# Two low parts moved out of the convolution's front, projections in a row, one Silu for four gates

**Trace summary.** The page is one execution under the profiler, slowest core; times in us unless marked ns, Lnnn a source line. Parts: engine busy times, 40 slices in busy tenths (PEclk is TensorE's granted clock), DMA queues, the critical chain, the costliest instruction groups (busy, mean ns, idle before and its releaser), DMA issues.

```text
span 191.5 us, 3693 instructions; the slowest of 8 cores (190.5 to 191.5 us)
## 1 busy us (share of the span) xinstructions
PE 177.0 (92%) x1315; PEld 156.2 (82%) x1315; DVE 151.3 (79%) x348; ACT 118.9 (62%) x258; POOL 65.1 (34%) x73
## 2 busy tenths in 40 slices
PE   7999999979889899999999899899999899999993
PEld 7888666557778699968946788899999698999993
DVE  1768679276969877978897999999999777999841
ACT  2464887993757635541478889997850069867330
POOL 4370356581210200003110399899995110000000
PEclk9999999999999999999999999999999999999999
DMA  6999999995000000000000600000515991000000
GB/s 143 244 328 322 315 327 330 348 329 207 2 0 3 0 0 0 3 0 0 2 0 2 216 7 2 3 2 0 179 71 187 285 298 57 0 3 0 0 0 27
DMA packets 5089, 20.31 MB, mean 106 GB/s; under 512 B 960, under 2 KB 1616, under 8 KB 3408
## 3 DMA queue, kind: packets, MB, share of 16 engines
q1 hardware_dynamic: 5072, 20.08, 33.2%
HBM read 19.94 MB, written 0.14 MB: 105 GB/s over the span
## 4 chain that ended last, share of the span: by engine, by line
PE 61%; DVE 23%; ACT 8%; issue 4%; POOL 2%; DVEq 0%; POOLq 0%; ACTq 0%
PE m_y L1391 6%; PE m_u L1376 5%; PE a_m L113 4%; ACT m_decay L1523 3%; DVE m_conv L1595 3%; PE a_m L438 2%; PE a_scoresT L426 2%; PE e_out L1762 2%; DVE s_won L1072 2%; PE e_turned L1803 2%; PE e_out L1764 2%; PE e_out L1763 2%; PE s_gate_up L1019 2%; PE e_gate L1764 2%; PE e_gate L1763 2%
## 5 line engine op out<-in xcount | busy, mean ns | idle before, releaser
L1646 DVE TENSOR_TENSOR_SCAN m_h<-m_decay,m_u 128x256 f32<-128x256 f32 x64 | 37.7, 662 | 0.8 <-ACT m_decay L1523 0.6
L1523 ACT ACTIVATE m_decay<-m_deltaT,m_A 128x256 f32<-128x256 f32 x64 | 26.9, 500 | 1.5 <-DVE m_h L1646 1.4
L221 DVE TENSOR_TENSOR experts_low<-experts,experts_high 128x768 fp32r<-128x768 f32 (+1 forms) x26 | 22.7, 900 | 0.0
L214 ACT ACTIVATE experts_high<-experts 128x768 fp32r<-128x768 f32 (+1 forms) x30 | 22.0, 795 | 0.0
L1376 PE MATMUL m_u<-m_b_diag,m_dxT 128*128 128x256 f32 x128 | 19.7, 296 | 1.5 <-ACT m_deltaT L1550 0.8
L1284 POOL TENSOR_TENSOR m_h<-m_h,m_C 128x512 f32<-128x512 f32 x15 | 19.0, 1286 | 2.6 <-DVE m_h L1646 2.6
L1376 PEld LDWEIGHTS m_u<-m_b_diag,m_dxT 128*128 128x128 f32 x128 | 16.5, 190 | 2.4 <-ACT m_deltaT L1550 1.0
L1391 PE MATMUL m_y<-m_h,identity 128*128 128x128 f32 x128 | 16.6, 275 | 0.0
L1391 PEld LDWEIGHTS m_y<-m_h,identity 128*128 128x128 f32 x128 | 15.6, 192 | 0.1
L1910 DVE SCALAR_TENSOR_TENSOR e_act<-e_up,e_share,e_silu 128x96 f32<-128x96 f32 (+2 forms) x34 | 8.9, 319 | 4.1 <-ACT e_silu L1847 2.3
L622 ACT ACTIVATE a_probsT<-a_scoresT 128x512 f32<-128x512 f32 x16 | 8.7, 595 | 3.4 <-PE a_scoresT L426 3.3
(11 more groups left out here) (392 smaller groups left out, 502.0 us busy)
## 6 DMA issues: line engine op xcount, KB each, us to landing
experts<-in_experts SPq DMA_DIRECT2D x9, 1152.0 KB, 15.5
f_gate<-in_f_gate SPq DMA_DIRECT2D x1, 1024.0 KB, 9.8
f_up<-in_f_up SPq DMA_DIRECT2D x1, 1024.0 KB, 12.7
f_down<-in_f_down SPq DMA_DIRECT2D x1, 1024.0 KB, 15.4
m_C<-c_scratch SPq DMA_DIRECT2D x1, 1024.0 KB, 6.1
wq<-in_wq SPq DMA_DIRECT2D x2, 256.0 KB, 4.3
wk<-in_wk SPq DMA_DIRECT2D x2, 256.0 KB, 5.4
m_in<-in_m_in SPq DMA_DIRECT2D x1, 512.0 KB, 16.0
```

The lines of the kernel that those rows point to most:

```text
L214: eng.activation(high[:, at], whole[:, at], ACT.Copy).then_inc(self.high_r, 1)
L221: eng.tensor_tensor(low[:, at], whole[:, at], high[:, at].bitcast(F32), ALU.subtract).then_inc({"dve": self.low_dve_r, "pool": self.low_po ...
L1523: op = eng.activation(dec[:, k % ND, n, :], delta[:, e, :], ACT.Exp, scale=A[:, at:at + 1])
L1646: op = eng.tensor_tensor_scan(hb[k % NB][:, n, :], dec[:, k % ND, n, :], ins[:, n, :], 0.0, ALU.mult, ALU.add)
```

**Timings so far.**

| what | us |
|---|---|
| time, median of 3 runs | 193.2 (193.17 to 193.58) |
| the profiled execution's own time | 193.29 |
| its span (slowest core) | 191.5 |
| spans of the 8 cores | 190.5 to 191.5 |
| PE busy | 177.0 (92%) |
| VectorE (DVE) busy | 151.3 (79%) |
| ScalarE (ACT) busy | 118.9 (62%) |
| GpSimd (POOL) busy | 65.1 (34%) |

**Task.**

```python
# block 3: feed-forward, of every four hidden values the two largest are kept
h = silu(x @ w_gate) * (x @ w_up)
a = abs(h.reshape(B, S, I // 4, 4)); keep = top_k(a, 2)
out = (h * mask(keep)) @ w_down
# block 4: state-space block, inner width 512, causal convolution with 4 taps
x = rmsnorm(resid) * norm_w
skip = x @ W_skip.T
x = x @ W_in.T
x = silu(conv1d(x, conv_w, causal) + conv_b)
delta = softplus(x @ W_d1.T @ W_d2.T + b_d2)
Bt, Ct = x @ W_Bm.T, x @ W_Cm.T
y = scan(x, delta, A, Bt, Ct)
y = (y + x * W_D) * silu(skip)
out = resid + y @ W_out.T
```

**Modification.** Two pieces of the experts' low parts (numbers 10 and 11, 128x768 each) leave VectorE's queue ahead of the convolution's taps; one goes ahead of the first comparison of the sparse stage, the other behind its last kept product. TensorE's four projections by `m_in` follow one another, and the four by `m_skip` come behind them, into another PSUM bank (`TR`). ScalarE takes the Silu of all four gates in one instruction of 128x512, behind the second block's `x2`, in place of four of 128x128, and its waits for the convolved blocks come later in its queue. The fourth projection waits for the first block's first tap instead of its copy and gate. The matmuls for delta and for B and C are written out, in the same order as before.

```diff
--- before.py
+++ after.py
@@ -1104,6 +1104,8 @@
                     eng.wait_ge(cleared, 1)
                 gated(u)
                 if u < 4:
+                    if u == 1:
+                        split.low(eng, "dve", 10)
                     if u:
                         wins(0, u)
                     else:
@@ -1128,6 +1130,7 @@
             for j in PLACES:
                 counted(FQ - 1, j)
                 keep(FQ - 1, j)
+            split.low(eng, "dve", 11)
 
         return (OUT, LN), o_ps, x_r
 
@@ -1210,6 +1213,7 @@
         xnT1_r, z_act, mv5_r = sem("xnT1_r"), sem("z_kept_r"), sem("mean_var5_r")
         padded, in_ps, cin_r, pad_r, gt_r, first_r, tap_r, cv_r, x2_r = (
             sem(n) for n in ("padded", "in_ps", "conv_in_r", "carried_r", "gate_r", "first_tap_r", "tap_r", "conv_r", "x2_r"))
+        gate_ps = sem("gate_ps")
         d1_ps, d1_r, d2_ps, z_r, az_r, ez_r, lz_r, dl_r, dx_r = (
             sem(n) for n in ("d1_ps", "d1_r", "d2_ps", "z_r", "abs_r", "exp_r", "ln_r", "delta_r", "dx_r"))
         bc_r = nm.bc_kept
@@ -1310,25 +1314,37 @@
             for e in range(KE):
                 cols = slice(e * P, (e + 1) * P)
                 if e >= 3:
-                    eng.wait_ge(cin_r, e - 1)
-                    eng.wait_ge(gt_r, e - 2)
+                    eng.wait_ge(first_r, e - 2)
                 for k in range(KD):
                     if e == 0 and k == 1:
                         eng.wait_ge(xnT1_r, 1)
-                    eng.matmul(IN[e % 3][:, 0:S], w["m_in"][0][:, k, cols], nm.xnT[:, k, :], start=(k == 0), stop=(k == KD - 1))
+                    mm = eng.matmul(IN[e % 3][:, 0:S], w["m_in"][0][:, k, cols], nm.xnT[:, k, :], start=(k == 0), stop=(k == KD - 1))
+                mm.then_inc(in_ps, 1)
+            for e in range(KE):
                 for k in range(KD):
-                    mm = eng.matmul(IN[e % 3][:, S:S + P], w["m_skip"][0][:, k, cols], nm.xnT[:, k, OWN_T],
+                    mm = eng.matmul(TR[:, e * P:(e + 1) * P], w["m_skip"][0][:, k, e * P:(e + 1) * P], nm.xnT[:, k, OWN_T],
                                     start=(k == 0), stop=(k == KD - 1))
-                mm.then_inc(in_ps, 1)
+            mm.then_inc(gate_ps, 1)
             for name in ("m_d1", "m_bc", "m_d2"):
                 eng.wait_ge(w[name][1], 16)
-            for e in range(KE):
-                eng.wait_ge(x2_r, e + 1)
-                d1_mm = eng.matmul(D1, w["m_d1"][0][:, e, :], x2[:, e, :], start=(e == 0), stop=(e == KE - 1))
-                if e == KE - 1:
-                    d1_mm.then_inc(d1_ps, 1)
-                bc_mm = eng.matmul(BC[0:2 * NS, 0:S], w["m_bc"][0][:, e, :], x2[:, e, :], start=(e == 0), stop=(e == KE - 1))
-            bc_mm.then_inc(bc_ps, 1)
+
+            def to_delta(i):
+                e = i
+                eng.wait_ge(x2_r, i + 1)
+                return eng.matmul(D1, w["m_d1"][0][:, e, :], x2[:, e, :], start=(i == 0), stop=(i == KE - 1))
+
+            def to_bc(i):
+                e = i
+                return eng.matmul(BC[0:2 * NS, 0:S], w["m_bc"][0][:, e, :], x2[:, e, :], start=(i == 0), stop=(i == KE - 1))
+
+            to_delta(0)
+            to_bc(0)
+            to_delta(1)
+            to_bc(1)
+            to_delta(2)
+            to_bc(2)
+            to_delta(3).then_inc(d1_ps, 1)
+            to_bc(3).then_inc(bc_ps, 1)
 
             def z(e):
                 eng.matmul(Z[e], w["m_d2"][0][:, e * P:(e + 1) * P], d1[:, :], start=True, stop=True).then_inc(d2_ps, 1)
@@ -1416,6 +1432,7 @@
             z(0)
             z(1)
             eng.wait_ge(b2_r, 1)
+            eng.wait_ge(gt_r, 1)
             for k in range(NBLK):
                 mm = eng.transpose(TR[:, k * NS:(k + 1) * NS], b_twice[:, k, :, :].rearrange("p g t -> p (g t)"),
                                    nm.ident[0:NS, 0:NS])
@@ -1483,10 +1500,13 @@
                 if e:
                     eng.activation(cin[:, e, :, KC - 1:], rows, ACT.Copy).then_inc(cin_r, 1)
                 eng.activation(cv[:, e, :, :], rows, ACT.Copy, scale=small.conv_w[:, e * KC + KC - 1:(e + 1) * KC]).then_inc(first_r, 1)
-                eng.activation(gate[:, e, :], IN[e % 3][:, S:S + P], ACT.Silu).then_inc(gt_r, 1)
-                if e:
-                    convolved(e - 1)
-            convolved(KE - 1)
+                if e == 2:
+                    convolved(0)
+            convolved(1)
+            eng.wait_ge(gate_ps, 1)
+            eng.activation(gate[:, :, :], TR[:, :].rearrange("p (e t) -> p e t", e=KE), ACT.Silu).then_inc(gt_r, 1)
+            convolved(2)
+            convolved(3)
             eng.preload_act_table_set("natural_log_exp_and_others")
 
             def logs(e):
@@ -1581,8 +1601,6 @@
             eng.tensor_scalar(nm.xnT[:, 1, :], NORM_T[1][:, 0:S], small.norm_w[:, 1:2], None, ALU.mult).then_inc(xnT1_r, 1)
             eng.wait_ge(ln.xn_r, 1)
             eng.tensor_tensor(nm.X[:, OWN, :], nm.X[:, OWN, :], nm.XN[:, OWN, :], ALU.add).then_inc(x_r, 1)
-            for n in range(10, 12):
-                split.low(eng, "dve", n)
             eng.wait_ge(padded, 1)
             for e in range(KE):
                 for q in range(KC - 1):
```

**Outcome.** New time over old: 0.9975, so close to no change.

The kernel with the change takes 192.68 us (median; 192.59 to 193.06), beside 193.21 us for the kernel before on the same chip (193.09 to 193.58). The ratio is 0.9975, 95% interval 0.9965 to 0.9985: faster by 0.25%, between 0.3 and 0.7 us. Executions in which some cores ran at a lower clock, and which took several per cent longer, are left out of every time and ratio in this document.

A forecast was written before the change was run, and what follows sets the result against it. The prediction took the sparse stage's first pass and the convolution's front, from input projections through ScalarE into VectorE's twelve taps, as deciding. -0.45 + 0.1 + 0.05 = -0.3 us, slightly more if issue time shrinks: 192.8 us, range 192.3 to 193.3.

The forecast's parts named there:

- The skip matmuls ahead of the first copy cost 0.45 us: Front of the convolution: with the four projections in a row, ScalarE's copy, the carry and first tap come about 0.45 us earlier.
- From the first tap on VectorE is full, so the row and the one Silu bring nothing more: Twelve taps fill VectorE for 5.88 us; faster supply from PE or ScalarE saves nothing there, the stretch only slides forward.
- The low parts end ahead of the taps' release, so their leaving saves almost nothing by itself: Ahead of the taps: low parts ended at 93.12, release at 93.34; removal saves almost nothing alone, but protects the earlier start.
- The 0.42 us in which VectorE waited for nothing visible ahead of the first tap: Issue time ahead of the first tap: may shrink once nothing runs ahead of it, gaining a little more than 0.3 us.
- Sparse stage: the first low part costs 0.1 us, the second nought to 0.1: VectorE: first low part delays the gated product, plus 0.1 us; second, ahead of the residual add, nought to 0.1 us.
- The skip products would delay the first delta product: Skip matmuls, 0.44 us a block, delay the first delta product but not the last, which waits for the last tap.
- The sum: Front and sparse stage together: -0.45 + 0.1 + 0.05 = -0.3 us, and a little more if issue time shrinks: 192.8 us.
- the hoped-for part of the issue time: Ahead of the first tap: a little gain beyond -0.3 us if the 0.42 us of issue shrinks; no size given.
- The strongest way to a slower kernel: Sparse stage: both low parts cost their full 0.9 us, comparisons' round trips missed twice: 194.5 us; slower by over 0.2%: 0.12.

**Why the prediction was right in its sum, and where its steps failed.**

The main cause of the measured outcome: the first of twelve back-to-back convolution taps on VectorE starts 0.45 us earlier (7.12 instead of 7.57 us after the residual add behind the sparse stage, from which all distances here are counted), because two hindrances were taken away together, and either one alone holds the tap where it was: the skip matmuls ahead of ScalarE's first copy, and the two low parts (subtractions of 128x768 on VectorE), which hold up GpSimd's carry of three columns. With the skip product put back ahead of the first signal the distance was 7.58 us; with the signal early and the two low parts back ahead of the taps it was 7.58 us too. Against that stands 0.10 us lost in the sparse stage.

- *The skip matmuls ahead of the first copy cost 0.45 us.* Right. ScalarE's idle time before its first copy fell from 1.47 to 1.02 us, and with that one product alone put back the tap was at 7.58 us again and the kernel took 193.39 us (1.0010 of the time before, interval 1.0001 to 1.0020).
- *From the first tap on VectorE is full, so the row and the one Silu bring nothing more.* Right. The twelve taps took 5.88 us before and 5.86 after. With each block's skip product again behind its own projection, but also behind that projection's signal, the first tap and the copy of the delta product came at the same distances to 0.01 us.
- *The low parts end ahead of the taps' release, so their leaving saves almost nothing by itself, and only keeps them from cutting into the earlier start.* By itself, right: moved alone they left the tap at 7.57 us and the kernel at 1.0005 of the time before. That they would cut into the earlier start came true as well, but this is the step that failed, in its mechanism and its size: the prediction counted only VectorE's time and put no number to it. By its own marks the low parts end 6.88 us after the residual add, 0.23 us behind ScalarE's earlier release at 6.65, so VectorE's time alone would take 0.23 us of the 0.45. In fact, with them in front and the early signal kept, the whole 0.45 us was lost (193.13 us, 1.0002 of the time before). They held up another engine: GpSimd's carry of three columns, which the first tap also waits for. With a subtraction of two SBUF inputs running on VectorE the carry took 0.77 instead of 0.32 us and ended 0.19 us behind that subtraction, and the tap started 0.52 us after the carry. Five copies out of PSUM, which kept VectorE busy until 6.7 us, left the carry at 0.32 us, and the tap was not late; so did one low part that ended 0.3 us ahead of the carry. The Trainium skill, page "SBUF — State Buffer", section "SBUF: two separate sides", says that VectorE and GpSimd share one pair of SBUF ports as an exclusive lock: of a VectorE operation with two SBUF inputs and a GpSimd operation that reads SBUF, the one that starts first has it for its whole instruction. By that rule the carry has to wait for the subtraction to end, and the trace with both low parts in front agrees (subtraction done at 93.09 us, carry at 93.28). A second place in the changed kernel agrees as well: the carry of the second block started 0.05 us after the first tap, whose inputs are in SBUF too, and took 0.54 instead of 0.30 us, which cost nothing, as the second block's tap comes later.
- *The 0.42 us in which VectorE waited for nothing visible ahead of the first tap may shrink once nothing runs ahead of it.* Wrong. With VectorE empty before the tap it stayed: the tap started 0.48 us after ScalarE's last product both before and after. It shrank to 0.12 us in the one run in which VectorE was at work, on the copies from PSUM, until the moment of the release.
- *Sparse stage: the first low part costs 0.1 us, the second nought to 0.1.* Right: the stage took 24.33 instead of 24.23 us, and all of it is the first one, since with only the second left there it took 24.23 us. The second fits into the idle time ahead of the residual add: 0.88 us from its start to the add's.
- *The skip products would delay the first delta product.* Wrong, and without weight. TensorE does the same four projections and four skip products ahead of it in either order, and it started 10.01 us after the residual add in both kernels; the last tap decides when the last delta product comes.
- *The sum.* The terms gave -0.3 us, the forecast with the hoped-for part of the issue time 192.8 us. The trace has -0.36 us from the residual add ahead of the sparse stage to the first scan, the timed medians -0.53 us, with an interval from -0.3 to -0.7. Most of the difference between -0.36 and -0.3 is the 0.05 us put down for the second low part, which cost nothing. The hoped-for part never came, and the timed median fell 0.17 us further than the marks do, within what the measurement leaves open. So that 192.8 lies as near to the measured 192.68 us as it does is in part luck.

The strongest way to a slower kernel, 0.9 us for each low part, did not come: their time fell into idle time of 0.48 and 0.79 us, and the next instruction of VectorE can start 0.87 us after theirs.

**What to carry to other kernels.**

Where one instruction waits for more than one engine, ask of each of them what holds it up, and not only of the engine on which work was put: filler work in idle time of VectorE can lengthen a GpSimd instruction that runs at the same time. Such filler is best placed where it ends before the small GpSimd step starts, or made of operations with one input, in PSUM. When two hindrances lie side by side ahead of one instruction, experiments on each alone show nothing or a loss (1.0002 and 1.0005 here), and only both together pay.

**What the runs showed of the hardware.**

The first tap stands behind four waits in VectorE's queue, two for GpSimd and two for ScalarE. When VectorE had come to rest before the last of them opened, the tap started 0.48 to 0.52 us after the last release, in the kernel before, in the change and in five of the six experiments (0.48 after ScalarE in before and after; 0.52 after GpSimd with both low parts in front). In the one run in which VectorE was at work until 92.96 us and the last release came at 92.94, the tap started at 93.06, 0.12 us after it. Why an idle VectorE takes 0.36 us longer is open, and no run kept the end of the work ahead fixed while it changed its kind. With this time gone, TensorE's chain of projections, skip products and delta products becomes the limit: the stretch from the first tap to the copy of the delta product grows by 0.2 us, so of the 0.35 us about 0.15 reach the first scan.

GpSimd's first carry took 0.32 us in seven of the eight kernels, also beside VectorE copies with one input in PSUM, and beside a subtraction of two SBUF inputs that ran on for 0.14 us (the kernel before). It took 0.77 us in the one kernel in which such a subtraction ran on for another 0.58 us when the carry started.
